# A token table made in routing, rows fetched and returned by the experts, and a plain last sum

### Which function is being tuned?

```python
def _L1_ffn_ref(x, Wg, bg, W1, W2, W3):
    TOP_K = 1
    B, S, D = x.shape
    E = Wg.shape[0]
    xf = x.reshape(B * S, D)
    gate = xf @ Wg.T + bg
    vals, idx = jax.lax.top_k(gate, TOP_K)
    probs = jax.nn.softmax(vals, axis=-1)
    dispatch = jnp.sum(jax.nn.one_hot(idx, E, dtype=x.dtype) * probs[..., None], axis=1)
    h = jax.nn.silu(jnp.einsum('td,efd->tef', xf, W1)) * jnp.einsum('td,efd->tef', xf, W2)
    out = jnp.einsum('tef,edf,te->td', h, W3, dispatch)
    return out.reshape(B, S, D)
...
t = t + _L1_ffn_ref(_ln_t(t), L1_ffn_Wg, L1_ffn_bg, L1_ffn_W1, L1_ffn_W2, L1_ffn_W3)
```

### What does the change do?

Nothing is sorted in HBM any more. `route_tokens` splits each token's place into its place in the block (`inner`, 0 to 127) and its block (`outer`, 0 to 71). For each of the 64 tiles of tokens it compares these with 0..127 and 0..71, which gives a 128 x 128 and a 128 x 72 table of zeros and ones, the second multiplied by a number that stands for the token; the sum of the 64 products of the two on TensorE is, for each place of each block, the index of its token (places that hold none get one of 128 spare rows). `experts` fetches the rows of a block from `xl` by that table with an indirect DMA, and returns the results to the tokens' own rows of `yt` with another, both issued by GpSimd; its pipeline has depth 4 and its loop 4 steps. `add_experts` reads `yt` in order in 16 groups of 512 rows, adds `t2` in place and stores them. `xsorted` and `ysorted` go, and only 128 spare rows of `xl` are cleared. In routing the weights are issued once the small tables have landed.

```diff
                           (xl_stored, 16 * i))
-                    dst = hbm["xl"].rearrange("(g k p) c -> g p k c", k=GT, p=P)[bass.ds(i, 1)]
+                    dst = hbm["xl"][0:T, :].rearrange("(g k p) c -> g p k c", k=GT, p=P)[bass.ds(i, 1)]
                     sp.dma_start(dst.rearrange("g p k c -> p (g k) c"), xs[:, s, :, :]).then_inc(xl_stored, 16)
 
...
 
             def step(t):
...
-def route_and_sort(nc, hbm, gates, dest, block_expert, w2, w3):
...
-    SLOTS = 4
+def route_tokens(nc, hbm, gates, token, block_expert, w2, w3):
...
+    WIDE = 4
...
-        starts, blocks = sb("starts", [P, NT]), sb("blocks", [1, BLOCKS])
+        starts, blocks = sb("starts", [P, NT]), sb("blocks", [P, BLOCKS])
+        places, tokens, spare = sb("places", [P, P]), sb("tokens", [P, NT]), sb("spare", [P, 1])
+        dest, inner, outer = sb("dest", [P, NT], I32), sb("inner", [P, NT], I32), sb("outer", [P, NT], I32)
+        inner_f, outer_f, worth = sb("inner_f", [P, NT]), sb("outer_f", [P, NT]), sb("worth", [P, NT])
+        at_place, at_block = sb("at_place", [P, 2, WIDE, P]), sb("at_block", [P, 2, WIDE, BLOCKS])
+        token_f = sb("token_f", [P, BLOCKS])
...
-        rows, spots = sb("rows", [P, SLOTS, D]), sb("spots", [P, SLOTS], I32)
+        found = pb("found", [P, 512])
...
+        marked, summed = sem("marked"), sem("summed")
...
         def _(sp):
-            for tile, name in ((earlier, "earlier"), (ones, "ones"), (falling, "falling"), (starts, "starts"), (blocks, "blocks")):
+            for tile, name in ((earlier, "earlier"), (ones, "ones"), (falling, "falling"), (starts, "starts"), (blocks, "blocks"),
+                               (places, "places"), (tokens, "tokens"), (spare, "spare")):
                 sp.dma_start(tile[:, :], hbm[name]).then_inc(loaded, 16)
-
-            def step(t):
-                i, s = t.item(0), t.slot(0)
-                waits(sp, (loaded, 80), (sorted_[s], 16 * (i // SLOTS)))
-                sp.dma_start(rows[:, s, :], hbm["xl"].rearrange("(j p) c -> j p c", p=P)[bass.ds(i, 1)].rearrange("j p c -> p (j c)")).then_inc(loaded_rows[s], 16)
-
-            march(sp, step, NT, 0, SLOTS)
 
         @block.tensor
         def _(pe):
-            pe.wait_ge(loaded, 80)
+            pe.wait_ge(loaded, 128)
             pe.wait_ge(chosen_ready, 1)
             for out, m in ((ranks, earlier), (totals, ones)):
                 nc.tensor.matmul(out[:, :, :].rearrange("p t e -> p (t e)"), m[:, :], chosen[:, :, :].rearrange("p t e -> p (t e)"),
                                  start=True, stop=True).then_inc(counted, 1)
+            for g in range(NT // WIDE):
+                pe.wait_ge(marked, 2 * g + 2)
+                for k in range(WIDE):
+                    mm = nc.tensor.matmul(found[:, 0:BLOCKS], at_place[:, g % 2, k, :], at_block[:, g % 2, k, :],
+                                          start=(g == 0 and k == 0), stop=(g == NT // WIDE - 1 and k == WIDE - 1))
+                mm.then_inc(summed, 1)
 
         @block.scalar
         def _(act):
+            act.wait_ge(loaded, 128)
             nc.scalar.dma_start(w2[:, :, :], hbm["laid_W2"]).then_inc(loaded_w, 16)
             nc.scalar.dma_start(w3[:, :, :], hbm["laid_W3"]).then_inc(loaded_w, 16)
             act.wait_ge(loaded_w, 32)
-
...
-        @block.gpsimd
-        def _(pool):
-            def step(t):
-                i, s = t.item(0), t.slot(0)
-                waits(pool, (loaded, 80), (loaded_rows[s], 16 * (i // SLOTS + 1)),
-                      (spot_ready, i + 1))
-                nc.gpsimd.indirect_dma_start(out=hbm["xsorted"], out_offset=bass.IndirectOffsetOnAxis(ap=spots[:, s:s + 1], axis=0),
-                                             in_=rows[:, s, :], in_offset=None).then_inc(sorted_[s], 16)
-
-            march(pool, step, NT, 0, SLOTS)
-            for s in range(SLOTS):
-                pool.wait_ge(sorted_[s], 16 * NT // SLOTS)
...
-            dve.wait_ge(loaded, 80)
+            dve.wait_ge(loaded, 128)
...
             then(v.tensor_copy(dest[:, :], spot_f[:, :]))
-            then(v.tensor_tensor(past[:, :, :], blocks[:, :].unsqueeze(2).broadcast_to([1, BLOCKS, E]),
+            then(v.tensor_scalar(inner[:, :], dest[:, :], P - 1, None, ALU.bitwise_and))
+            then(v.tensor_scalar(outer[:, :], dest[:, :], 7, None, ALU.logical_shift_right))
+            then(v.tensor_copy(inner_f[:, :], inner[:, :]))
+            then(v.tensor_copy(outer_f[:, :], outer[:, :]))
+            then(v.tensor_tensor(worth[:, :], tokens[:, :], inner_f[:, :], ALU.subtract))
+            for g in range(NT // WIDE):
+                need(dve, summed, g - 1)
+                tiles = slice(WIDE * g, WIDE * g + WIDE)
+                wide = lambda t, n: t[:, tiles].unsqueeze(2).broadcast_to([P, WIDE, n])
+                v.tensor_tensor(at_place[:, g % 2, :, :], places[:, :].unsqueeze(1).broadcast_to([P, WIDE, P]), wide(inner_f, P), ALU.is_equal).then_inc(marked, 1)
+                then(v.tensor_tensor(at_block[:, g % 2, :, :], blocks[:, :].unsqueeze(1).broadcast_to([P, WIDE, BLOCKS]), wide(outer_f, BLOCKS), ALU.is_equal))
+                v.tensor_tensor(at_block[:, g % 2, :, :], at_block[:, g % 2, :, :], wide(worth, BLOCKS), ALU.mult).then_inc(marked, 1)
+            then(v.tensor_tensor(past[:, :, :], blocks[0:1, :].unsqueeze(2).broadcast_to([1, BLOCKS, E]),
                                  src[0:1, :].unsqueeze(1).broadcast_to([1, BLOCKS, E]), ALU.is_ge))
             then(v.tensor_reduce(passed[:, :], past[:, :, :], AX.X, ALU.add))
             then(v.tensor_scalar(expert[:, :], passed[:, :], float(E - 1), None, ALU.min))
             then(v.tensor_copy(block_expert[:, :], expert[:, :]))
-
-            def step(t):
-                i, s = t.item(0), t.slot(0)
-                need(dve, sorted_[s], 16 * (i // SLOTS))
-                v.tensor_copy(spots[:, s:s + 1], dest[:, bass.ds(i, 1)]).then_inc(spot_ready, 1)
-
-            march(dve, step, NT, 0, SLOTS)
-
-
-
-def experts(nc, hbm, block_expert, w1, w2, w3):
...
-    n, depth, unroll = BLOCKS, 3, 2
...
+    n, depth, unroll = BLOCKS, 4, 4
...
-        x = sb("x", [P, 2, D])
+        x, got, put = sb("x", [P, 4, D]), sb("got", [P, 4], I32), sb("put", [P, 4], I32)
...
-        y = sb("y", [P, 2, D])
+        y = sb("y", [P, 4, D])
...
+        got_ready, put_ready = sem("got_ready"), sem("put_ready")
+        fetched, returned = [sem(f"fetched{s}") for s in range(4)], sem("returned")
...
+        @block.gpsimd
+        def _(pool):
             def step(t):
                 if t.has(0):
                     i, s = t.item(0), t.slot(0)
-                    waits(sp, (loaded_w, 16), (loaded, 16 * i),
-                          (turned_x, i - 1))
-                    sp.dma_start(x[:, s, :], hbm["xsorted"].rearrange("(j p) c -> j p c", p=P)[bass.ds(i, 1)].rearrange("j p c -> p (j c)")).then_inc(loaded, 16)
-                if t.has(3):
-                    i, s = t.item(3), t.slot(3)
-                    waits(sp, (loaded_w, 16), (y_out, i + 1),
-                          (stored, 16 * i))
-                    sp.dma_start(hbm["ysorted"].rearrange("(j p) c -> j p c", p=P)[bass.ds(i, 1)].rearrange("j p c -> p (j c)"), y[:, s, :]).then_inc(stored, 16)
-
-            march(sp, step, n, depth, unroll)
-            sp.wait_ge(stored, 16 * n)
+                    waits(pool, (got_ready, 1), (got_ready, i + 1), (turned_x, i - 3))
+                    nc.gpsimd.indirect_dma_start(out=x[:, s, :], out_offset=None, in_=hbm["xl"],
+                                                 in_offset=bass.IndirectOffsetOnAxis(ap=got[:, s:s + 1], axis=0)).then_inc(fetched[s], 16)
+                if t.has(4):
+                    i, s = t.item(4), t.slot(4)
+                    waits(pool, (got_ready, 1), (put_ready, i + 1), (y_out, i + 1), (returned, 16 * i))
+                    nc.gpsimd.indirect_dma_start(out=hbm["yt"], out_offset=bass.IndirectOffsetOnAxis(ap=put[:, s:s + 1], axis=0),
+                                                 in_=y[:, s, :], in_offset=None).then_inc(returned, 16)
+
+            march(pool, step, n, depth, unroll, 1)
+            pool.wait_ge(returned, 16 * n)
 
...
+                if t.has(2):
+                    i, s = t.item(2), t.slot(2)
+                    pe.wait_ge(fetched[s], 16 * (i // 4) + 16)
...
             def step(t):
-                if t.has(1):
-                    i, s = t.item(1), t.slot(1)
+                if t.has(0):
+                    i, s = t.item(0), t.slot(0)
+                    need(dve, fetched[s], 16 * (i // 4))
+                    nc.vector.tensor_copy(got[:, s:s + 1], token[:, bass.ds(i, 1)]).then_inc(got_ready, 1)
+                if t.has(2):
+                    i, s = t.item(2), t.slot(2)
                     dve.wait_ge(turned_x, i + 1)
                     need(dve, up_ready, 2 * (i - 1))
-                    nc.vector.tensor_copy(xT[:, s, :, :].rearrange("p r t -> p (r t)"), tr[0:D2, 0, 0:2 * P]).then_inc(x_out, 1)
```

(152 more changed lines are left out.)

### What does the profiler show before the change?

The page is one execution under the profiler, slowest core; times in us unless marked ns, Lnnn a source line. Parts: engine busy times, 40 slices in busy tenths (PEclk is TensorE's granted clock), DMA queues, the critical chain, the costliest instruction groups (busy, mean ns, idle before and its releaser), DMA issues. The chain is left out here.

```text
span 4156.8 us, 80865 instructions
## 1 busy us (share of the span) xinstructions
PE 3581.4 (86%) x24758; PEld 2323.4 (56%) x24759; DVE 2268.5 (55%) x4653; ACT 1823.7 (44%) x3854; POOL 786.5 (19%) x620
## 2 busy tenths in 40 slices
PE   6979699999999999687779999997599996069991
PEld 3547355555555555366645555554588886046660
DVE  2333588888888888256567777775233332212222
ACT  1222266666666666433346666665233331012221
POOL 3000233333333333033301010101011110410005
PEclk9977799999999999799979999999799998589995
DMA  4525533333333332256622222222411111311114
GB/s 119 165 86 202 114 68 66 66 66 66 66 66 66 66 66 56 53 167 198 200 84 77 74 73 76 71 78 64 147 46 45 45 34 48 112 55 36 36 36 125
DMA packets 248027, 352.10 MB, mean 85 GB/s; under 512 B 48712, under 2 KB 175593, under 8 KB 243018
## 3 DMA queue, kind: packets, MB, share of 16 engines
q1 hardware_dynamic: 233752, 309.99, 28.8%
q0 software_dynamic: 13952, 35.15, 3.0%
q10 hardware_dynamic: 232, 5.78, 0.5%
HBM read 197.03 MB, written 152.57 MB: 84 GB/s over the span
## 5 line engine op out<-in xcount | busy, mean ns | idle before, releaser
L690 DVE TENSOR_REDUCE a_Mh<-a_ring 128x1 f32<-128x512 f32 x1536 | 960.2, 682 | 245.5 <-PE a_ring L579 245.1
L653 ACT ACTIVATE a_W<-a_sc 128x512 f32<-128x512 f32 x1536 | 793.3, 609 | 490.8 <-PE a_sc L592 490.6
L579 PE MATMUL a_ring<-a_K,a_Qh 63*128 63x512 f32 x1536 | 628.8, 448 | 37.1 <-DMA a_E<-scratch_klo 33.5
L956 DVE TENSOR_REDUCE a_Mh<-a_ring 128x1 f32<-128x512 f32 (+3 forms) x1152 | 568.2, 551 | 133.4 <-PE a_ring L844 98.1
L917 ACT ACTIVATE a_W<-a_sc 128x512 f32<-128x512 f32 (+3 forms) x1152 | 507.5, 492 | 289.0 <-PE a_sc L861 274.5
L592 PE MATMUL a_sc<-a_Qh,a_K 64*128 64x512 f32 x1536 | 565.1, 418 | 4.0 <-DMA a_Qh<-a_Mt 1.1
L592 PE MATMUL a_sc<-a_Ql,a_K 64*128 64x512 f32 x1536 | 540.2, 400 | 0.0
L592 PE MATMUL a_sc<-a_Qh,a_E 64*128 64x512 f32 x1536 | 531.3, 394 | 0.0
L839 PE MATMUL a_ring<-a_K,a_A 48*128 48x512 f32 (+3 forms) x1152 | 434.5, 442 | 31.0 <-DMA a_K<-scratch_khi 26.3
L857 PE MATMUL a_sc<-a_A,a_K 49*128 49x512 f32 (+3 forms) x1152 | 400.9, 406 | 0.1
L592 PEld LDWEIGHTS a_sc<-a_Qh,a_K 64*128 64x128 f32 x1536 | 267.2, 186 | 214.7 <-issue 139.4
(11 more groups left out here) (219 smaller groups left out, 4858.0 us busy)
## 6 DMA issues: line engine op xcount, KB each, us to landing
a_X<-scratch_relw SPq DMA_DIRECT2D x96, 256.0 KB, 4.9
a_V<-scratch_v SPq DMA_DIRECT2D x96, 256.0 KB, 3.4
a_K<-scratch_khi SPq DMA_DIRECT2D x288, 64.0 KB, 2.5
scratch_v<-n_vst SPq DMA_DIRECT2D x8, 1536.0 KB, 6.5
scratch_relw<-rp_relw SPq DMA_DIRECT2D x3, 4096.0 KB, 11.7
scratch_relh<-rp_relh SPq DMA_DIRECT2D x3, 4096.0 KB, 11.7
a_X<-scratch_qT SPq DMA_DIRECT2D x96, 128.0 KB, 3.9
a_X<-scratch_relh SPq DMA_DIRECT2D x96, 128.0 KB, 4.2
```

The source lines that it names most:

```text
L579: nc.tensor.matmul(ring[:, b, :], Qh[rows, s, j, c * P:c * P + P], K[rows, s, j, :], start=True, stop=True).then_inc(max_ready, 1)
L653: nc.scalar.activation(W[:, kt % 2, a, j, 512 * h:512 * h + 512], sc[:, u % BANKS, :], ACT.Exp).then_inc(w_ready, 1)
L690: nc.vector.tensor_reduce(Mh[:, t.slot(d), j, c, a:a + 1], ring[:, bank, :], AX.X, ALU.max).then_inc(max_used, 1)
L956: nc.vector.tensor_reduce(Mh[:, t.slot(d), 1 - u % 2, c, o // 512:o // 512 + 1], ring[:, bank, 0:w], AX.X, ALU.max).then_inc(max_used, 1)
```

### What were the times without the change?

| what | value |
|---|---|
| median of 3 runs | 4174.4 us (4158.43 to 4174.63) |
| the profiled execution's own time | 4158.5 us |
| its span | 4156.8 us |
| TensorE busy | 3581.4 us (86%) |
| VectorE busy | 2268.5 us (55%) |
| ScalarE busy | 1823.7 us (44%) |
| GpSimd busy | 786.5 us (19%) |
| HBM read, written | 197.03 MB, 152.57 MB |

### What happened to the run time?

Change in run time: -3.6%.

| what | before | after |
|---|---|---|
| median time | 4171.0 us (4 runs) | 4019.9 us (4018.5 to 4022.5, 4 runs) |
| profiled execution | 4158.5 us | 4020.5 us |
| span | 4156.8 us | 4018.9 us |
| HBM read, written | 197.03, 152.57 MB | 190.88, 139.30 MB |

The ratio is 0.9644, with a 95% interval of 0.9621 to 0.9666: 151 us less by the medians, 138 us less by the two profiled executions. The difference between the two is the spread of the kernel before, whose other executions (4167.6 to 4174.6 us) lie above the profiled one.

What follows compares the result with a forecast made beforehand. Three stretches (feed-forward start, routing and sorting, last sum) were taken as bound by transfers, not TensorE. 18 + 97 + 35 - 4 = 146 us off 4174.4 gave near 4028, stated as 4025 us, range 3990 to 4065.

Steps and rivals of the forecast that it cites:

- The clear: Start of the feed-forward stage: clearing xsorted, 7.1 MB, disappears; 23 us at 302 GB/s, counted as 18 us less.
- The small tables ahead of the weights: Routing: with the small tables landing first, the first reduction starts near 3512 instead of 3543.1, 31 us less.
- From the first scatter, or now the first round of the token table, to the experts' first product: Routing: scatter and drain, 3564 to 3669, become 30 us of rounds and about 9 us to the first product; 66 us less.
- the weights land meanwhile: Routing: the weights' loads were to land during the 16 rounds, put at 30 us together.
- The experts: Experts: two more GpSimd issues per block, 2.5 us with gaps, under TensorE's 5.3 us; 4 us added for filling, draining, registers.
- The prediction's rival: Experts: indirect fetches and returns pace blocks at 7.6 us, adding 165 us, ending near 4195; chance of slower 0.02.
- The last sum: Last sum: 6.3 MB in and 6.3 MB out at 302 GB/s, 42 us, with ends and contention 54; 35 us less.
- The step from the sum's 4028 to 4025: Whole kernel: the terms gave a time near 4028 us, and the prediction then said 4025 us.

### Why was the prediction right, and the step that missed?

The prediction was 4025 us within 3990 to 4065, and the kernel took 4019.9.

**What made the kernel faster.** The experts' rows used to go through HBM in stages of their own, with TensorE idle: a cleared buffer, a scatter into it, a gather out of it. Now they are fetched and returned while TensorE works. By the two timelines that removed 84.7 us from routing (163.8 us from the tables' issue to the experts' first product, now 79.1), 38.4 us from the last sum (88.8 to 50.4) and 17.0 us from the start of the feed-forward stage, and cost 2.6 us in the experts. With 2.3 us less in the rest of the feed-forward stage and 1.9 us more ahead of it, that is the 138 us between the profiled executions. The medians are 151 us apart; the other 13 us are the spread of the kernel before, whose profiled execution was its fastest. An execution of that code with only the order of its loads changed shows where such spread can lie: its last attention stage ended 22.6 us later, at a granted clock of 0.96 against 1.00.

**The clear, forecast 18 us: right, 17.0.** With the clear put back in the new kernel, which then took 4043.6 us in one execution, TensorE's wait at that place went from 36.0 to 53.5 us. Little of it was the stage's weights, though the forecast had other loads in mind there. The first group of rows was held up behind 7.1 MB of zeros, and landed after 19.9 us instead of 5.7.

**The small tables ahead of the weights, forecast 31 us: right in size, 32.5, but not worth it by itself.** The same order of loads in the kernel before started the first reduction 3.1 us after the tables' issue, and not 37.8, and changed the time by nothing (0.9997, 0.9979 to 1.0016). The scatters that then started sooner went at one per 8.8 us as long as W3 was landing, and at one per 1.3 us after. In the new kernel the 32.5 us count, because the steps from the tables to the finished token table move no rows by DMA. With only the order undone there, the weights issued at once, the first product came 46.9 us later and the kernel took 4076.3 us. That is more than 32.5, since there are now eight tables to delay.

**From the first scatter, or now the first round of the token table, to the experts' first product, forecast 39 us: wrong, 53.4.** The prediction gave 30 us for the 16 rounds (in each, VectorE makes the tables of zeros and ones for four tiles of tokens and TensorE multiplies them) and 9 us to the first product, and said that "the weights land meanwhile". The rounds took 31 us, with the short arithmetic behind them. The weights did not land meanwhile: VectorE was done at 3545.0 and the experts began at 3563.0. The reason is a DMA share of 0.13 at 54 GB/s, which is 2 of 16 engines. The kernel before shows it too, from 3526 to 3536 us; the window read before the prediction, 3543 to 3565, had 0.18 at 67 GB/s, which pointed the same way and was not read so. W3, the weights of the experts' product down, lies on 118 partitions, and its transfer uses two engines. With the same load issued as 112 and 6 partitions the weights landed at 224 GB/s, the wait of 18.0 us became 0.6, the stretch from the tables' issue to the first product fell from 79.1 to 61.6 us, and the kernel took 4001.7 us. The forecast had taken the weights' bandwidth as if all 16 engines carried it. The Trainium skill, DMA: Bandwidth & Descriptors, section "Why a DMA increments its semaphore by 16 and not by 1", says that a transfer uses the largest number of engines, at most 16, that divides the slowest dimension of both its sides; for 118 that is 2 and for 112 it is 16, and the shares of 0.13 and 0.94 agree.

This also changes what the old kernel's routing time was made of. With the sort kept, but the tables first and W3 in two parts, the same stretch took 127.2 us and not 163.8, and the kernel was 40 us faster (0.9904). The tables first alone left it at 162.6 us. So 35 us of the old stage came from W3's two engines once the tables were out of their way, and the order of the loads gave 1 us. With the tables first on both sides, the token table makes the stretch 79.1 us instead of 162.6 while W3 is one load, and 61.6 instead of 127.2 with W3 in two parts. The second difference, 66 us, is what it saves over the scatter; the other 18 us of this change are that it suffers less from W3's slow landing.

**The experts, forecast +4 us: right, +2.6.** Two indirect DMAs per block cost GpSimd 0.97 and 0.99 us, and TensorE stays 98% busy at the full clock. The prediction's rival, that fetches and returns pace the experts at 7.6 us per block and the time ends near 4195, did not come: TensorE waits for the first two fetches (22.7 and 0.6 us) and for none after them. The 7.6 us had no row behind them. The last return shows: 7.3 us pass from the experts' last copy to the first load of the last sum, against 2.5 us from that copy to the old stage's first instruction. They are part of the 50.4 us.

**The last sum, forecast 35 us: right, 38.4.** The forecast took the bytes at 302 GB/s, and the stage moved them at 300. The old stage was paced by GpSimd, which issued 64 gathers at one per 1.25 us, 80 us in all. The rival, that four times larger transfers did it, has no support: with single tiles and the same bytes in flight the sum took 40.1 us against 43.1, in the one execution that was profiled.

So the forecast of the whole was right in part by luck. Its stages add up to 146 us, and the profiles show 138; the miss of 14 us behind the first round was made up in part by smaller misses the other way, and the rest by the median of the kernel before, which lies 13 us above its profiled execution. The step from the sum's 4028 to 4025 had no reason given.

### What carries over to other kernels?

Read the DMA share of a window as a number of engines before taking a bandwidth from it. Here 0.13 meant two of 16, and that transfer went on for 53 us after the others (3508 to 3561) and slowed whatever shared its two engines. Where a large load has a number of partitions that is no multiple of 16, try issuing the rest as a transfer of its own, as with 112 and 6 here. An earlier start of a chain is only worth what its next user of the same resource leaves of it. And indirect DMAs, which as a stage of their own took 1.25 us per tile, were all but free beside 5.4 us of TensorE work per block.

### What did the runs show of the hardware?

- Two DMA engines carried W3 at 54 GB/s, 27 each, at a share of 0.13; over all 16, at a share of 0.94, the same weights came at 224 GB/s, about 15 each. So here the share told the number of engines at work, and the bandwidth would have told a wrong one.
- A small transfer was held up by the row, and not by the bytes ahead of it, on an engine that also carried long rows from another queue: 33 short rows beside rows of 24.6 KB took 37.8 us, and a scatter of 128 rows, 8 per engine, took 8.8 us instead of 1.3, 1.1 us a row in both. 64 short rows took 69.7 us, but W3 itself ended at that moment. The Trainium skill, DMA: Bandwidth & Descriptors, section "Issuing engines are not separate DMA queues", says that DMAs issued by different engines run on the same 16 DMA engines and interleave; the tables were issued by SyncE and the weights by ScalarE, and the trace agrees.
- 16 groups of 384 KB and 64 tiles of 96 KB, loads and stores on two queues, reached 300 and 315 GB/s with the same 16 tiles of buffers.
- The 128 small products of the token table ran at the lower clock (0.50 of full speed) through all 29 us in which they ran, though TensorE was busy in that time; before them it had stood idle for 14.6 us. The profile gives 426 ns for each, and they overlap, one per 227 ns.
